# Graph attention: one sign ahead of the bank reads, and the sums' passes spread over two rounds

## The edit

ScalarE makes the first sign of the next block's fourth pair ahead of its reads of the banks, and the second behind them. VectorE moves the mask of that pair behind the second pair's matrices, and spreads the sums' passes over rounds 0 and 1 of the next block, where they all stood in round 0; the store of the result goes from round 1 to round 2. Rounds 2 and 3 are written out on VectorE, where rounds 1 and 2 were a loop.

```diff
-                                if jq == 1 and ib > 0:
+                                if jq == 2 and ib > 0:
                                     store(h, ib - 1, m - 1)
-                                if jq == 1 and entry:
+                                if jq == 2 and entry:
                                     store(h - 1, NIB - 1, m - 1)
...
             def rounds(m, s, last):
-                for k in range(AHEAD, PAIRS):
-                    signs(m, s, 0, k)
                 with act.Fori(1, ROUNDS) as jq:
                     for k in range(PAIRS):
                         signs(m, s, jq, k)
-                if not last:
-                    act.wait_ge(f1_loaded[1 - s], ONE + 16 * ((m + 1) // 2) + 16)
-                    for k in range(AHEAD):
-                        signs(m + 1, 1 - s, 0, k)
+                if last:
+                    rest_out(m)
+                    return
+                act.wait_ge(f1_loaded[1 - s], ONE + 16 * ((m + 1) // 2) + 16)
+                for k in range(PAIRS - 1):
+                    signs(m + 1, 1 - s, 0, k)
+
+                words_free(m + 1, 0, PAIRS - 1)
+                sign(m + 1, 1 - s, 0, PAIRS - 1, 0)
                 rest_out(m)
+                sign(m + 1, 1 - s, 0, PAIRS - 1, 1)
...
             with dve.Fori(0, BLOCKS - 1) as m:
-                rest_of(m, (m + 1, 0))
-                mask_ahead(m + 1, 0, 0, None)
+                for jq in range(2, ROUNDS):
+                    round_of(m, jq)
+
+                masked(m + 1, 0, 2)
                 high_part(m + 1, 0, 0)
                 read_first(m)
                 low_part(m + 1, 0, 0)
-                mask_ahead(m + 1, 0, 1, None)
-                high_part(m + 1, 0, 1)
+                pair(m + 1, 0, 1, None)
+                masked(m + 1, 0, 3)
+                high_part(m + 1, 0, 2)
                 scale_rest(m)
-                low_part(m + 1, 0, 1)
+                low_part(m + 1, 0, 2)
+                masked(m + 1, 1, 0)
+                pair(m + 1, 0, 3, None)
+                masked(m + 1, 1, 1)
+                masked(m + 1, 1, 2)
+                high_part(m + 1, 1, 0)
                 add_parts(m)
-                mask_ahead(m + 1, 0, 2, (m + 1, 1))
-                high_part(m + 1, 0, 2)
+                low_part(m + 1, 1, 0)
+                masked(m + 1, 1, 3)
+                high_part(m + 1, 1, 1)
                 invert(m)
-                low_part(m + 1, 0, 2)
+                low_part(m + 1, 1, 1)
+                masked(m + 1, 2, 0)
+                high_part(m + 1, 1, 2)
                 normalise(m)
-                pair(m + 1, 0, 3, (m + 1, 1))
-            rest_of(BLOCKS - 1, None)
+                low_part(m + 1, 1, 2)
+                pair(m + 1, 1, 3, (m + 1, 2, 1))
+            for jq in range(2, ROUNDS):
+                round_of(BLOCKS - 1, jq, True)
```

More of the change, by code:

```diff
@@ L1176, in _, with sign, words_free, signs @@
         def _(act):
-            AHEAD = 3
-            def signs(m, s, jq, k):
-                h, R = m // NIB, m * ROUNDS + jq
+            def sign(m, s, jq, k, byte):
+                h = m // NIB
+                nc.scalar.activation(sign_byte[k][:, 1 - byte, :], f1b[s][:, 0, :], ACT.Sign,
+                                     bias=f12[:, U * jq + 2 * k + byte, bass.ds(H + h, 1)]).then_inc(y_ready[k], 1)
+            def words_free(m, jq, k):
+                R = m * ROUNDS + jq
                 act.wait_ge(t_ready[2 * k], ONE + R)
                 act.wait_ge(w_moved[k], ONE + 16 * R)
+            def signs(m, s, jq, k):
+                words_free(m, jq, k)
                 for byte in range(2):
-                    nc.scalar.activation(sign_byte[k][:, 1 - byte, :], f1b[s][:, 0, :], ACT.Sign,
-                                         bias=f12[:, U * jq + 2 * k + byte, bass.ds(H + h, 1)]).then_inc(y_ready[k], 1)
+                    sign(m, s, jq, k, byte)
             def rest_out(m):
@@ L1200, in rounds @@
                         signs(m, s, jq, k)
-                if not last:
-                    act.wait_ge(f1_loaded[1 - s], ONE + 16 * ((m + 1) // 2) + 16)
-                    for k in range(AHEAD):
-                        signs(m + 1, 1 - s, 0, k)
+                if last:
[6 more added lines that the diff above has]
+                sign(m + 1, 1 - s, 0, PAIRS - 1, 0)
                 rest_out(m)
+                sign(m + 1, 1 - s, 0, PAIRS - 1, 1)
             act.wait_ge(f1_loaded[0], ONE + 16)
-            for k in range(AHEAD):
+            for k in range(PAIRS):
                 signs(0, 0, 0, k)
@@ L1241, in low_part, with pair, two_on, round_of @@
                 matrices(m, jq, 2 * k + 1, w[:, k, 0:IB])
[L1243 to L1251, removed]
+            def pair(m, jq, k, ahead):
+                if ahead is not None:
+                    masked(*ahead)
                 high_part(m, jq, k)
                 low_part(m, jq, k)
+            def two_on(m, jq, k, last):
+                if k < PAIRS - 2:
+                    return m, jq, k + 2
+                if jq < ROUNDS - 1:
+                    return m, jq + 1, k + 2 - PAIRS
+                return None if last else (m + 1, 0, k + 2 - PAIRS)
+            def round_of(m, jq, last=False):
+                for k in range(PAIRS):
+                    pair(m, jq, k, two_on(m, jq, k, last))
             def row_factors(m, banks):
@@ L1287, in normalise @@
                                         .to_broadcast([P, CB, D]), ALU.mult).then_inc(res_ready, 1)
[L1289 to L1294, removed]
             nc.vector.memset(w[:, :, 0:1], 0).then_inc(w_cleared, 1)
@@ L1298, in _ @@
             masked(0, 0, 1)
-            for k in range(PAIRS):
-                pair(0, 0, k, (0, 1))
+            for jq in range(2):
+                round_of(0, jq)
             with dve.Fori(0, BLOCKS - 1) as m:
-                rest_of(m, (m + 1, 0))
-                mask_ahead(m + 1, 0, 0, None)
+                for jq in range(2, ROUNDS):
+                    round_of(m, jq)
+                masked(m + 1, 0, 2)
                 high_part(m + 1, 0, 0)
```

## What the kernel has to compute

```python
Wh = einsum('ni,hio->hno', x, W)
f1, f2 = einsum('hno,ho->hn', Wh, a1), einsum('hno,ho->hn', Wh, a2)
e = leaky_relu(f1[:, :, None] + f2[:, None, :], 0.2)
attn = softmax(where(adj[None] > 0, e, -9e15), axis=-1)
h = einsum('hnm,hmo->hno', attn, Wh)
...
x = layernorm(x + h)
```

## The kernel as it stood

| what | value |
|---|---|
| time | 4480.43 us, median of 3 (4480.04 to 4484.93) |
| profiled execution | 4481.46 us, its span 4479.7 us |
| TensorE matmul busy | 3917.8 us (87%) |
| VectorE busy | 3664.0 us (82%) |
| ScalarE busy | 2999.1 us (67%) |
| signs (L1184) | 1536, 2534.7 us, mean 1712 ns over two sizes |
| masks (L1222) | 768, 800.5 us, mean 1042 ns over two sizes |
| matrices (L1229, L1232, four groups) | 768 each, 505.3 to 509.4 us, mean 658 to 663 ns |
| copies `w<-y` of 512 KB | 512, median 2.9 us from issue to landing |

### Profiler output for the unedited kernel

The page is one execution under the profiler, slowest core; times in us unless marked ns, Lnnn a source line. Parts: engine busy times, 40 slices in busy tenths (PEclk is TensorE's granted clock), DMA queues, the critical chain, the costliest instruction groups (busy, mean ns, idle before and its releaser), DMA issues. The chain is left out here.

```text
span 4479.7 us, 205001 instructions
## 1 busy us (share of the span) xinstructions
PE 3917.8 (87%) x87138; PEld 3509.9 (78%) x87138; DVE 3664.0 (82%) x5589; ACT 2999.1 (67%) x2180; POOL 233.6 (5%) x104
## 2 busy tenths in 40 slices
PE   6969999999999687999999999596999999998680
PEld 3449999999998337999999999542999999998350
DVE  7879999999998777999999999796677667776657
ACT  4568889898887338988888888443555556554422
POOL 1310000000000240000000000043000000000000
PEclk8989999999999798999999999788999999999875
DMA  8964344434442644444444443353223232321626
GB/s 332 373 223 155 145 151 158 159 145 153 162 153 106 224 171 151 160 160 149 151 155 155 155 150 138 134 200 144 95 96 115 81 126 82 124 87 63 235 94 214
DMA packets 375365, 697.19 MB, mean 156 GB/s; under 512 B 92000, under 2 KB 190304, under 8 KB 363008
## 3 DMA queue, kind: packets, MB, share of 16 engines
q1 hardware_dynamic: 371072, 688.01, 42.2%
q10 hardware_dynamic: 4224, 8.39, 0.5%
HBM read 242.35 MB, written 118.42 MB: 81 GB/s over the span
## 5 line engine op out<-in xcount | busy, mean ns | idle before, releaser
L1184 ACT ACTIVATE y<-f1b,f 128x2048 int8<-128x2048 f32 (+1 forms) x1536 | 2534.7, 1712 | 468.3 <-DVE T L1232 414.4
L1339 PE MATMUL acc<-val,S 128*128 x40960 | 1786.3, 200 | 126.4 <-DVE S L1229 123.7
L1339 PE MATMUL acc<-val,T 128*128 x40960 | 1751.3, 199 | 0.0
L1339 PEld LDWEIGHTS acc<-val,S 128*128 128x128 bf16 x40960 | 1610.2, 98 | 161.7 <-issue 140.8
L1339 PEld LDWEIGHTS acc<-val,T 128*128 128x128 bf16 x40960 | 1592.7, 98 | 0.0
L1222 DVE TENSOR_TENSOR y<-y,mask 128x1024 int32<-128x1024 int32 (+1 forms) x768 | 800.5, 1042 | 160.1 <-ACT y L1184 139.0
L1229 DVE TENSOR_SCALAR S<-w,beta 128x2048 bf16<-128x2048 int16 (+1 forms) x768 | 505.3, 658 | 122.2 <-PE acc L1339 108.2
L1232 DVE TENSOR_SCALAR T<-w,beta 128x2048 bf16<-128x2048 int16 (+1 forms) x768 | 509.4, 663 | 101.0 <-PE acc L1339 71.3
L1232 DVE TENSOR_SCALAR T<-y,beta 128x2048 bf16<-128x2048 int16 (+1 forms) x768 | 506.9, 660 | 63.1 <-PE acc L1339 63.0
L1229 DVE TENSOR_SCALAR S<-y,beta 128x2048 bf16<-128x2048 int16 (+1 forms) x768 | 506.4, 659 | 2.6 <-PE acc L1339 2.6
L975 POOL TENSOR_TENSOR vh<-vf,vh 128x1040 f16<-128x1040 f32 (+1 forms) x64 | 155.7, 2443 | 2675.9 <-ACT vh L934 2675.8
(11 more groups left out here) (191 smaller groups left out, 2066.3 us busy)
## 6 DMA issues: line engine op xcount, KB each, us to landing
w<-y SPq DMA_DIRECT2D x512, 512.0 KB, 2.9
adj_raw<-in_adj SPq DMA_DIRECT2D x64, 1024.0 KB, 7.9
w<-y SPq DMA_DIRECT2D x256, 256.0 KB, 2.3
values<-vh SPq DMA_DIRECT2D x64, 520.0 KB, 3.0
val<-values SPq DMA_DIRECT2D x64, 520.0 KB, 4.5
f1b<-f_rows SPq DMA_DIRECT2D x32, 1024.0 KB, 5.0
attended<-part SPq DMA_DIRECT2D x48, 512.0 KB, 3.9
values<-vh SPq DMA_DIRECT2D x32, 516.0 KB, 2.7
```

Of the source, the lines that this page charges most:

```text
L1184: nc.scalar.activation(sign_byte[k][:, 1 - byte, :], f1b[s][:, 0, :], ACT.Sign, bias=f12[:, U * jq + 2 * k + byte, bass.ds(H + h, 1)]).the ...
L1339: last = nc.tensor.matmul(acc[:, c // CPB, at:at + D1], M[u % 2][:, c * P:(c + 1) * P], val[:, U * jq + u, v0:v0 + D1], start=False, stop= ...
```

## Forecast, written ahead of the run

In the first two layers VectorE feeds TensorE with about 0.2 us a pair to spare, and its wait for signs at block edges bounds them. 30 edges x 1.6 = 48 us less gives 4432 us, range 4402 to 4464.

## Measured

The kernel now needs 1.5% less time.

The changed kernel takes 4413.38 us (median of 4, 4410.97 to 4414.73) against 4480.45 us: a ratio of 0.9847, 95% interval 0.983 to 0.9865, 67 us less. The forecast was 4432 us, 48 us less.

What follows compares the result with a forecast made beforehand.

Steps and rivals of the forecast that it cites:

- the 2.74 us wait: At a block's edge in the first two layers: VectorE's wait for the fourth pair's signs, claimed to vanish with the later mask.
- the third layer: Third attention layer: TensorE waits 1.0 us in all in 12 blocks at its edges, so nothing is won there.
- ScalarE's 4.74 us of idle time: ScalarE's idle time before its bank reads at one edge; the change puts one sign of 1.92 us into it.
- 1.6 us in the likeliest case: Gain per block edge, from laying the new order along one edge; 30 edges in two layers give 48 us.
- VectorE's new waits for buffers: At an edge, VectorE runs at most two chunks ahead, so about 1.7 us of freed time goes into waiting for buffers.
- bounds of 1.0 to 2.4 us an edge: Span of the gain per block edge in the first two layers, from laying out the new order with measured durations.
- short waits of TensorE: At an edge, the later passes of the sums still put four or five short waits on TensorE.
- The risk that was named: Last copy lands late, early sign holds up ScalarE's reads and TensorE's restart: 10 us slower, about 4490 us; slower by over 0.2%: 0.05.
- 1.2 us of room: Time left in ScalarE's gap: the sign's copy, issued 6.1 us before the read, lands in 2.9 us; the sign takes 1.92.

## Review

### Why the prediction was right, and where its sum was off

**The cause.** The kernel became 67 us faster because VectorE no longer stands in line for the signs of the next block's fourth pair at a block's edge. That wait was 2.74 us at one edge, 34.2 us over 13 edges, and it is gone. VectorE works its list in order and feeds TensorE with about 0.2 us to spare per pair of chunks (3.8 us for a mask and four matrices, against TensorE's 4.02 us), so its idle time came out as TensorE's: 45.7 us of recorded waits over these 13 edges, 15.8 after. One line moved in the kernel before, the fourth pair's mask from ahead of the second pair's matrices to behind `add_parts`, takes the wait away and 56 us with it (4483.71 to 4427.72 us). The Trainium skill, Perfetto Trace Analysis, "Optimization Strategy", says to look for the gaps on the busiest engine and follow each to what releases it; the trace agrees, in two steps: TensorE's gap ends with VectorE's `S`, and the gap in front of that with ScalarE's signs. The same section says that a gap that repeats can mean too few buffers. Here it meant an order: the 2.7 us gap went with the buffers as they were.

**What one line leaves: open in part.** With that line alone the kernel was 14 us slower than the changed one (4427.72 against 4413.38 us). Neither the early sign nor the spread of the sums' passes is needed for it, since with either of them put back alone the kernel took 4413.33 and 4412.41 us. What these two kernels keep, and the kernel with one moved line lacks, are the later places of the masks behind the fourth pair's, and the later store. In the kernel with one moved line the fourth pair's mask and the next one stand in a row, and TensorE waits 1.61 us behind them. With the passes in round 0 and the second of these masks behind a pair's matrices, no wait there was above 0.71 us, and round 0 (the first four pairs) took 18.68 us instead of 19.12: 0.44 us an edge, 13 us over 30 edges. So the masks' places are the likely source, but no run moved them without the early sign and the spread.

**The direction and the edge: right.** The prediction held that VectorE's order at the edge bounds the first two layers, that the 2.74 us wait would vanish, and that the third layer would win nothing. The last holds as well: its blocks take 61.83 us before (bank reads 3387.83 to 4129.75, 12 edges) and 61.77 after (3379.75 to 4059.18, 11 edges), under 1 us in all.

**The early sign: it fits its gap, but it isn't needed.** The prediction told the gain as one story, a sign moved into ScalarE's 4.74 us of idle time and the mask moved back. These are two cures for one wait. With VectorE's new order and ScalarE's old one the kernel took 4413.33 us, the same time; with the early sign alone, 4421.94 us, most of the gain. The later mask alone won 56 us, the early sign alone 63, and the spread with the later places of the other masks 41: 160 us in sum, where all together won 67.

**The size of the gain per edge: short by the lead.** The prediction put 1.6 us in the likeliest case, and 2.2 to 2.3 came. The term that it took off for VectorE's new waits for buffers, about 1.7 us, was sized rightly: four matrices start 1.33, 0.99, 1.07 and 0.94 us after the one before, where 0.66 us is the distance without a wait, 1.69 us in all. (The trace records only 1.32 us of idle time there, since a matrix's record of 0.75 us runs on into the next.) The stretch from VectorE's bank read to its last matrix of round 1 (the second four pairs) became 1.63 us shorter, nearly the 1.6. What the sum then lacks is the lead, the time from the start of that last matrix to TensorE's start of round 2: it was 3.79 us and is 3.13, and those 0.66 us are TensorE's time too. At 30 edges they are 20 us, against the 19 by which the forecast was too high. That the prediction left out just this is a reading: it says that it laid out the new order, but doesn't show how it came to 1.6. Its bounds of 1.0 to 2.4 us an edge stand for 4450 to 4408 us; the range that it gave, 4402 to 4464, is wider, without a reason.

**The spread: no gain on top.** The prediction let the sums' passes go into short waits of TensorE, without asking what their new places are worth. With the passes put back into round 0 the kernel took 4412.41 us, the same. The spread uses up 0.66 us of lead, but VectorE's stretch is 0.69 us longer with it (33.54 against 32.85 us), and that is its waits for free buffers: 1.69 against 1.00 us by starts, as no pass stands where `S` and `T` are full.

**The risk that was named was read from the wrong copy.** The prediction gave the early sign 1.2 us of room, since "its copy" was issued at 1010.84 us, 6.1 us before the read. Masks and copies run two pairs ahead of the matrices, so that copy already belonged to the next block's second pair. The last pair's own copy follows the mask of 1001.36 us, at 1002.60 us, 14.3 us before the read. The other thing that the sign must wait for is VectorE's first `T` of the last pair, and the prediction doesn't name it: in the changed kernel that `T` is recorded from 994.88 us for 0.75 us, and the sign starts at 995.76 and is done 2.63 us before the read. The danger, a read held up by a sign, was smaller than told, and it hung on VectorE rather than on the copy.

### What to carry to other kernels

When an engine that works in order waits on another, look first whether the waiting instruction can stand later in its own list: one line gave 56 of about 70 us. Several cures for one wait don't add up, so price each alone and against the others in place. And follow the gain past the end of the wait: what an edge wins is the feeder's shorter stretch of work plus the lead that it may run down, and a pass moved to a later round moves the loss along with it.

### What was unexpected in the hardware

A short wait costs more than its record. In round 0 of the kernel before, the trace records four waits of TensorE, 1.36, 0.22, 1.31 and 0.74 us, 3.63 in all, yet the round took 20.99 us where the undisturbed fourth round takes 16.17: 4.82 us lost. The lines show where the rest is. A group of 32 matmuls is recorded with 1.17 us, but without a wait the next group starts 1.0 us after it; so the record of a wait begins about 0.17 us too late. The next round's first group starts 1.16 us after the one before it, which is 0.15 us lost without any record. And 32 matmuls right behind a wait take 1.27 us instead of 1.17, with the next group 1.1 us after them, at a granted clock of 1.00 (1018.87 to 1039.86 us). Four times 0.17 and 0.10 us, and 0.15, are 1.23 us, about the 1.19 that the records lack. On VectorE it is the same: matrices recorded with 0.75 us start 0.66 us apart, and waits of 1.32 us by the records cost 1.69. The distance between starts is the safer measure.
